# First group of a fused transformer block: other PSUM banks, other order

## The chip, the cores and the metric

The kernel runs on one NeuronCore of a Trainium2 chip. The metric is the device time of one execution in microseconds (us). Engines: PE (TensorE, matrix products into PSUM), DVE (VectorE), ACT (ScalarE), POOL (GpSimd) and SP (SyncE, which issues most transfers here). The engines run their own instruction streams in the order in which they are written, and wait for each other only by semaphores.

## The reference

One transformer block on 32 sequences of 64 tokens, 256 channels, 16 heads, float32:

```python
def _adaln(x, c, norm_w, scale_w, scale_b, shift_w, shift_b):
    sc = jax.nn.silu(c)
    shift = sc @ shift_w.T + shift_b
    scale = jnp.clip(sc @ scale_w.T + scale_b + 1.0, 0.1, 10.0)
    norm = jnp.maximum(jnp.linalg.norm(x, axis=-1, keepdims=True) * x.shape[-1] ** (-0.5), EPS)
    return x / norm * norm_w * scale[:, None, :] + shift[:, None, :]
# attention: q, k, v = split(x @ qkv_w.T); softmax(q k^T / 4, masked keys at -inf) v, then @ proj_w.T + proj_b
# mlp: x1, x2 = split(x @ w1.T + b1); silu(x1) * x2 @ w2.T + b2
x = x + attention(adaln(x, c), mask)
x = x + mlp(adaln(x, c))
```

## The kernel before

The 2048 tokens are worked on in 4 groups of 512 (8 sequences, 4 tiles of 128 tokens: two sequences a tile). A float32 product is made of three passes of a rounded float32 type: each operand is split into a high part (rounded, made by ACT) and a low part (the rest, made by DVE or POOL), and `product` runs hi*hi, lo*hi and hi*lo over two blocks of 128 channels, so a 128x512 result takes 6 matmuls (12 for both channel blocks).

PSUM is divided by hand: `ps_a` has four banks of 512 columns, `ps_c` two and `ps_m` two. The semaphores say when a bank may be written again.

The whole order is written out by hand, one function per engine, and the functions have the same names on all engines. Before the loop comes a start and `first_group`; then `stage_x(g, m)` (attention of group g beside the MLP of group m = g - 1) and `stage_y` (rest of the MLP, q, k, v of group g + 1) alternate.

- Start: SP issues the transfers in one queue: x of group 0, the vectors, weights chunk 0 in two halves (k, then q), the first copy of the mask (`mask_first_loaded`), more weights. DVE turns the mask into `mask_bias` (`masks`), makes `scale_w`, and normalises the first two tiles of x (`x_norms_first`), which PE transposes (`x_transposed(0)`, L367). PE spreads the mask to a table in `ps_c` (`mask_table`, L349), which DVE copies out (`mask_tab_copied`).
- q, k, v of group 0: `k_proj(0)` into banks 2 and 3 of ps_a, `exp_table` (four small matmuls, L338 and L339, into ps_m), `q_proj(0)` into banks 0 and 1 of ps_a, `v_proj(0)` into ps_m. ACT and DVE each place one chunk of q into `by_head` in four copies (L804, L1205), two for the first four sequences and two for the last four.
- `first_group`: group 0 has a softmax of its own kind. For each tile n: `first_scores(n)` (L413, L420), DVE's maximum (L1298), its transpose (L434), transposed scores (`scores_t`, L444, L451), exponentials on ACT, `first_p_times_v` (L471, L479), DVE's reciprocal of the sums and `o_t` (L1319, L1323), the output product (`projection`, L554) and the residual sum `x1_add` (L1365). Then each tile of x1 is normalised: squares on ACT (L884), power -1/2 on POOL (L1045), clamp on DVE (`x1_clamp`, L1379), scaling on ACT (`x1_norm`, L890); all four tiles are transposed by PE (`x1_transposed`, L562) into ps_c and become h2, the input of the MLP (L1252, L1260, and the low part L1270).
- Between these PE makes k, q and v of group 1. k goes to ps_m, q to banks 0 and 1 of ps_a, V to banks 2 and 3 of ps_a, from where ACT places it into `v_diag` (`v_placed`, eight copies, L863).
- `scores(1, t)` (L499) writes columns in all four banks of ps_a, so scores(1, 0) waits for `vdiag_built`. Then DVE masks (`scores_masked`, L1338) and takes the maximum (L1346), POOL subtracts it (`subtract_max`, L1037), ACT takes the exponential (L868), PE transposes the probabilities (`p_transposed`, L517), ACT copies them (L876), and PE sums and multiplies with V (`p_times_v`, L531, L540).
- MLP: `mlp_gate` and `mlp_up` (L310 into the two banks of ps_m), ACT's `gate_parts` (L901, L902, which free the gate bank by `gate_read`), DVE's `gate_up` (L1387, `up_read`) and `gated` (L1395), ACT's `g_first` (L908), `g_second` on DVE or POOL (L1401, L1059).

Of the kernel before, what the change touches and what calls it, by code (L numbers as in the profile page):

```python
# [12 lines left out]
P = 128  # L13
# [35 lines left out]
def block_kernel(nc, x, cond_t, mask, weights, proj_w, mod_w, vecs, rows, out):  # L49
# [3 lines left out]
    with ExitStack() as ctx:  # L53
# [174 lines left out]
        def v_bank(g, t):  # L228

            if g == 1:  # L230
                return ps_a[:, 2 + t // 2, (t % 2) * C:(t % 2 + 1) * C]
            return (ps_m if is0(g) else ps_c)[:, t // 2, (t % 2) * C:(t % 2 + 1) * C]

        def k_bank(g, c):

            return ps_m[:, c, :] if g == 1 else ps_a[:, 2 + c, :]

# [14 lines left out]
        def _(sp):  # L252
# [52 lines left out]
        def _(pe):  # L305
# [76 lines left out]
            def q_proj(g, chunks=range(CK)):  # L382
                pe.wait_ge(h1_scaled, CK * g + CK)
                if g == 1:
                    pe.wait_ge(first_exp_done, TILES)
                for c in chunks:
                    product(ps_a[:, c, :], wq, h1, slice(c * P, (c + 1) * P), slice(0, GTOK), CK).then_inc(q_done, 1)

            def v_proj(g, tiles):
                for t in tiles:  # L390
# [4 lines left out]
                    elif g == 1:  # L395
                        pe.wait_ge(x1_done, TILES)
# [88 lines left out]
            def scores(g, t):  # L485
# [7 lines left out]
                else:  # L493
                    pe.wait_ge(vdiag_built, 2 * TILES)
# [62 lines left out]
            def x1_transposed(g):  # L557
                pe.wait_ge(x1_normed, TILES * g + TILES)
                pe.wait_ge(x1_done, TILES * g + TILES)
                for c in range(CK):  # L560
                    for t in range(TILES):
                        last = pe.transpose(ps_c[:, c, t * P:(t + 1) * P], x1_nrm[:, t, c * P:(c + 1) * P], ident[:])  # L562
# [66 lines left out]
            def stage_x(g, m, more):  # L629
                lead = g == 1  # L630
                for t in range(TILES):
# [3 lines left out]
                    p_transposed(g, t)  # L635
                    mlp_up(m, a)
# [18 lines left out]
            def first_group():  # L655
# [26 lines left out]
                projection(0, 3)  # L682
                q_proj(1, (1,))
                k_proj(1, (1,))
                x1_transposed(0)
                v_proj(1, range(TILES))
                mlp_gate(0, 0)
                scores(1, 0)
                mlp_up(0, 0)
                scores(1, 1)  # L690
# [31 lines left out]
            exp_table()  # L722
# [3 lines left out]
            v_proj(0, (0, 1))  # L726
            pe.wait_ge(consts_built, 4)
# [12 lines left out]
        def _(act):  # L740
# [57 lines left out]
            def first_q_copy():  # L798
                act.wait_ge(heads_ready, 2)
                act.wait_ge(q_done, 1)  # L800
                for half in range(2):
                    seqs = slice(half * BG // 2, (half + 1) * BG // 2)
                    for e in range(2):
                        act.activation(by_head[:, 0, seqs, e, :], ps_a[:, 0, :].rearrange("p (s q) -> p s q", q=SEQ)[:, seqs],  # L804
# [42 lines left out]
            def q_copy(g, chunks=range(CK)):  # L847
                for c in chunks:
                    act.wait_ge(q_done, CK * g + c + 1)
                    act.activation(plain[:, c, :], ps_a[:, c, :], ACT.Copy).then_inc(q_copied, 1)  # L850
# [707 lines left out]
```

## Time and profile before

| | |
|---|---|
| median of 3 runs | 277.6 us |
| the runs | 274.7, 277.6, 278.24 us |
| the profiled execution | 275.41 us |
| its span, first to last instruction | 273.6 us |
| PE busy | 258.4 us (94%) |
| DVE busy | 185.0 us (68%) |
| ACT busy | 156.0 us (57%) |
| POOL busy | 98.7 us (36%) |
| mean granted clock of PE | 0.986 of full |

A granted clock of 1.00 is 2.4 GHz, 0.50 is 1.2 GHz. A busy PE isn't always a fast PE: matmuls overlap, and at the lower clock the same work is busy for longer. All times within the execution count from its first instruction.

### The profile page before, as it was taken

The numbers are of one execution on the slowest core, as the hardware profiler recorded it, in microseconds if no ns is written. First come the engines' busy times: TensorE is split into PE (matmuls) and PEld (weight loads), VectorE is DVE, ScalarE is ACT, GpSimd is POOL, SyncE is SP. The second block draws the span as 40 slices with busy tenths as digits, with TensorE's granted clock in tenths as the row PEclk, the third lists the DMA queues.
The fourth block names the chain that finished last, engine by engine and source line by source line (L and its number), as shares of the span: only waits on it lengthen the run. The fifth ranks groups of instructions, "written<-read, shape, count | busy, mean of one in ns | idle before, by whom it ended". The sixth has DMA issues, their size and how long they took to land.

```text
span 273.6 us, 7070 instructions
## 1 busy us (share of the span) xinstructions
PE 258.4 (94%) x2980; PEld 218.3 (80%) x2980; DVE 185.0 (68%) x292; ACT 156.0 (57%) x316; POOL 98.7 (36%) x96
## 2 busy tenths in 40 slices
PE   7899898988699799999999999999999999999995
PEld 7788786865577687999777889898787889988895
DVE  5664876455688786654699969564789875466653
ACT  5547574574548667445568884536566662255540
POOL 1366367402923462502324841503254532040000
PEclk9799999999799999999999999999999999999999
DMA  6943200000200000100300000100000000100002
GB/s 237 348 136 100 80 6 2 2 0 2 77 2 2 1 2 0 43 0 22 96 2 2 0 2 2 38 19 22 4 1 2 0 2 22 58 0 2 0 0 77
DMA packets 6798, 9.69 MB, mean 35 GB/s; under 512 B 1008, under 2 KB 5360, under 8 KB 6768
## 3 DMA queue, kind: packets, MB, share of 16 engines
q1 hardware_dynamic: 6480, 8.70, 9.7%
q8 instruction: 23, 0.38, 0.6%
q10 hardware_dynamic: 288, 0.56, 0.5%
q14 instruction: 7, 0.06, 0.1%
HBM read 7.15 MB, written 2.10 MB: 34 GB/s over the span
## 4 chain that ended last, share of the span: by engine, by line
PE 79%; DVE 7%; ACT 5%; issue 4%; DMA 2%; POOL 1%; SPq 1%; DVEq 0%; ACTq 0%; POOLq 0%
PE ps_m L310 26%; PE ps_m L607 12%; PE ps_a L310 11%; PE ps_c L554 4%; PE ps_a L517 3%; PE ps_c L531 2%; PE ps_a L499 2%; PE ps_c L310 2%; PE ps_a L607 2%; PE ps_c L607 2%; DMA mask_raw<-mask 2%; PE ps_a L367 1%; PE ps_c L540 1%; PE ps_c L562 1%; PE ps_a L420 1%
## 5 line engine op out<-in xcount | busy, mean ns | idle before, releaser
L310 PE MATMUL ps_m<-h_hi,w_hi 128*128 128x512 f32 x116 | 50.3, 434 | 2.2 <-ACT gate L902 1.5
L310 PE MATMUL ps_m<-h_lo,w_hi 128*128 128x512 f32 x116 | 46.1, 397 | 0.0
L310 PE MATMUL ps_m<-h_hi,w_lo 128*128 128x512 f32 x116 | 46.0, 396 | 0.0
L908 ACT ACTIVATE g_hi<-gate 128x512 fp32r<-128x512 f32 x32 | 20.3, 634 | 39.2 <-DVE gate L1395 39.2
L1037 POOL TENSOR_TENSOR s_sb<-s_sb,s_max 128x1024 f32<-128x1024 f32 x12 | 23.1, 1921 | 32.4 <-DVE s_max L1346 32.4
L1387 DVE SCALAR_TENSOR_TENSOR gate<-ps_m,vec,gate 128x512 f32<-128x512 f32 x28 | 20.9, 747 | 15.1 <-PE ps_m L310 12.4
L310 PEld LDWEIGHTS ps_m<-h_hi,w_hi 128*128 128x128 f32 x116 | 22.2, 192 | 8.3 <-ACT gate L902 1.9
L1059 POOL TENSOR_TENSOR g_lo<-gate,g_hi 128x512 fp32r<-128x512 f32 x12 | 15.9, 1324 | 35.7 <-ACT g_hi L908 35.7
L607 PE MATMUL ps_m<-w_hi,g_hi 128*128 128x256 f32 x96 | 27.8, 289 | 0.0
L607 PE MATMUL ps_m<-w_lo,g_hi 128*128 128x256 f32 x96 | 27.0, 281 | 0.0
L607 PE MATMUL ps_m<-w_hi,g_lo 128*128 128x256 f32 x96 | 27.0, 281 | 0.0
L310 PEld LDWEIGHTS ps_m<-h_hi,w_lo 128*128 128x128 f32 x116 | 22.1, 190 | 5.1
L1353 DVE RECIPROCAL sum_inv<-ps_c 128x256 f32<-128x256 f32 x12 | 21.1, 1758 | 6.2 <-PE ps_c L531 6.2
L310 PEld LDWEIGHTS ps_m<-h_lo,w_hi 128*128 128x128 f32 x116 | 22.3, 192 | 3.7
L1395 DVE SCALAR_TENSOR_TENSOR gate<-w_raw,gate 128x512 f32<-128x512 f32 x32 | 23.5, 735 | 0.9
L901 ACT ACTIVATE w_raw<-ps_m,half_b 128x512 f32<-128x512 f32 x28 | 19.0, 679 | 7.7 <-PE ps_m L310 5.5
L1045 POOL TENSOR_TENSOR x_pow<-x_ssq,neg_half 128x1 f32<-128x1 f32 x16 | 11.5, 716 | 29.2 <-ACT x_nrm L884 29.2
L902 ACT ACTIVATE gate<-ps_m,half_b 128x512 f32<-128x512 f32 x28 | 19.0, 680 | 0.0
L1054 POOL TENSOR_TENSOR y<-x,mlp_b 128x256 f32<-128x256 f32 x16 | 12.6, 793 | 17.9 <-DMA out<-y 17.9
L1401 DVE TENSOR_TENSOR g_lo<-gate,g_hi 128x512 fp32r<-128x512 f32 x20 | 14.4, 720 | 6.3 <-ACT g_hi L908 6.3
L1338 DVE SCALAR_TENSOR_TENSOR s_sb<-ps_a,exp_tab,mask_add 128x1024 f32<-128x1024 f32 x12 | 15.4, 1279 | 4.8 <-PE ps_a L499 4.8
L607 PEld LDWEIGHTS ps_m<-w_lo,g_hi 128*128 128x128 f32 x96 | 18.1, 188 | 0.2
(186 smaller groups left out, 624.6 us busy)
## 6 DMA issues: line engine op xcount, KB each, us to landing
out<-y SPq DMA_DIRECT2D x16, 128.0 KB, 1.7
x_in<-x SPq DMA_DIRECT2D x3, 512.0 KB, 3.9
gate<-weights SPq DMA_DIRECT2D x2, 512.0 KB, 5.2
y<-weights SPq DMA_DIRECT2D x2, 512.0 KB, 5.0
w_raw<-weights SPq DMA_DIRECT2D x2, 512.0 KB, 4.3
w_raw<-weights SPq DMA_DIRECT2D x3, 256.0 KB, 5.1
x<-x SPq DMA_DIRECT2D x1, 512.0 KB, 4.2
s_sb<-mod_w ACTq DMA_DIRECT2D x1, 512.0 KB, 5.0
```

What stands on the lines that cost most here:

```text
L310: last = pe.matmul(dst, lhs[a][:, k, lhs_at], rhs[b][:, k, rhs_at], start=(k == 0 and (a, b) == PARTS[0]), stop=(k == n - 1 and (a, b) == ...
L607: last = pe.matmul(dst, g_t[a][:, j, t * P:(t + 1) * P], w2[b][:, j, :], start=(j == 0 and (a, b) == PARTS[0]), stop=(j == FJ - 1 and (a, ...
L901: act.activation(gate_tanh[:, j % 2, :], bank[:, 0, :], ACT.Tanh, bias=half_b1[:, j:j + 1], scale=0.5)
L902: act.activation(gate[:, j % 2, :], bank[:, 0, :], ACT.Identity, bias=half_b1[:, j:j + 1], scale=0.5)\
L908: act.activation(g_hi[:, j, :], gate[:, j % 2, :], ACT.Copy).then_inc(g_hi_done, 1)
L1037: pool.tensor_tensor(s_v, s_v, s_max[:, t % 2, :].unsqueeze(2).broadcast_to([P, HEADS, SEQ]), ALU.subtract).then_inc(max_subtracted, 1)
L1059: pool.tensor_tensor(g_lo[:, j, :], gate[:, j % 2, :], g_hi[:, j, :].bitcast(F32), ALU.subtract)\
L1338: dve.scalar_tensor_tensor(out=heads(s_sb[:, t % 2, :]), in0=ps_spt[:, :, 0, :], scalar=exp_tab[:, 1, n:n + 1], in1=mask_add[:, n, :].unsq ...
L1353: dve.reciprocal(inv, ps_sum).then_inc(sum_inverted, 1)
L1387: dve.scalar_tensor_tensor(out=gate[:, j % 2, :], in0=bank[:, 1, :], scalar=vec[:, MLP_B1 + FJ + j:MLP_B1 + FJ + j + 1], in1=gate[:, j % 2 ...
L1395: dve.scalar_tensor_tensor(out=gate[:, j % 2, :], in0=gate_tanh[:, j % 2, :], scalar=1.0, in1=gate[:, j % 2, :], op0=ALU.add, op1=ALU.mult ...
L1401: dve.tensor_tensor(g_lo[:, j, :], gate[:, j % 2, :], g_hi[:, j, :].bitcast(F32), ALU.subtract)\
```

## The change

Five things, all before the steady part of the program.

1. SP issues the first mask transfer ahead of weights chunk 0. On POOL x_power(1) stands ahead of w_split_lo(1).
2. q of group 0 goes to ps_c (the mask table's banks, after it has been copied out). exp_table stands behind q_proj(0) and the first half of V on PE, and behind the q copies on DVE. first_scores(0) waits for the first two of the four q copies on either engine; all four are waited for by first_scores(2) and by the first transposed maximum, which also writes to ps_c.
3. In first_group DVE's clamps of tiles 0 and 1 stand behind later work; ACT's squares of tile 3 stand ahead of the copy of q chunk 0; the second k chunk of group 1 is made by PE ahead of the second q chunk, and placed by DVE (`k_copy_second`) instead of ACT.
4. The transposes of x1 of group 0 go to banks 2 and 3 of ps_a, and V of group 1 to ps_c. scores(1, 0) waits for `h2_scaled` (DVE has read the transposes) instead of `vdiag_built`, and stands between the two halves of V; scores(1, 1) stands between mlp_gate(0, 0) and mlp_up(0, 0). DVE masks them ahead of gate_up(0, 0).
5. In the first stage_x, mlp_up of tile 0 stands ahead of the transposes of the probabilities.

```diff
         def v_bank(g, t):
-            if g == 1:
-                return ps_a[:, 2 + t // 2, (t % 2) * C:(t % 2 + 1) * C]
             return (ps_m if is0(g) else ps_c)[:, t // 2, (t % 2) * C:(t % 2 + 1) * C]
+        def q_bank(g, c):
+            return ps_c[:, c, :] if is0(g) else ps_a[:, c, :]
+        def x1t_bank(g, c):
+            return ps_a[:, 2 + c, :] if is0(g) else ps_c[:, c, :]
...
             sp.dma_start(vec[:], vecs).then_inc(vec_loaded, 16)
+            sp.dma_start(mask_raw[row_tile(0), :], mask).then_inc(mask_first_loaded, 16)
             load_w(0)
-            sp.dma_start(mask_raw[row_tile(0), :], mask).then_inc(mask_first_loaded, 16)
...
             def q_proj(g, chunks=range(CK)):
+                if is0(g):
+                    pe.wait_ge(mask_tab_copied, 2)
...
             def v_proj(g, tiles):
                     elif g == 1:
-                        pe.wait_ge(x1_done, TILES)
+                        pe.wait_ge(o_done, TILES)
...
             def first_scores(n):
                 if n == 0:
-                    pe.wait_ge(q_copied, 4)
-                    pe.wait_ge(q_second_copied, 4)
+                    pe.wait_ge(q_copied, 2)
+                    pe.wait_ge(q_second_copied, 2)
+                if n == 2:
+                    pe.wait_ge(q_copied, 4)
+                    pe.wait_ge(q_second_copied, 4)
             def max_transposed(n):
                 if n == 0:
-                    pe.wait_ge(mask_tab_copied, 2)
+                    pe.wait_ge(q_copied, 4)
+                    pe.wait_ge(q_second_copied, 4)
             def scores(g, t):
                 else:
-                    pe.wait_ge(vdiag_built, 2 * TILES)
+                    pe.wait_ge(h2_scaled, CK)
...
# PE, stage_x
+                    if lead and t == 0:
+                        mlp_up(m, a)
+                        p_transposed(g, t)
+                    else:
+                        p_transposed(g, t)
+                        mlp_up(m, a)
# ACT, first_group
+                x1_squares(0, 3)
                 q_copy(1, (0,))
-                x1_squares(0, 3)
                 x1_norm(0, 3)
                 q_copy(1, (1,))
-                k_copy(1, (1,))
# POOL, start
+            x_power(1)
             w_split_lo(1)
-            x_power(1)
# DVE
+            def k_copy_second():
+                dve.wait_ge(k_done, 2 * CK)
+                for e in range(2):
+                    dve.tensor_scalar(by_head[:, 1, :, e, :], k_bank(1, 1).rearrange("p (s k) -> p s k", k=SEQ),
+                                      head_eo[:, e:e + 1], None, ALU.mult).then_inc(k_copied, 1)
```

Where things stand in a row, at three places (in the rows of the changed kernel the line numbers are those of the changed file, some 6 to 22 higher).

PE, from the k product to the first scores. Before (L310 into ps_a is first k, then q, into ps_m V; L338 and L339 are the exp table, L413 and L420 the first scores):

```order
L310 MATMUL ps_a<-h_hi,w_lo 128x512
L338 MATMUL ps_m<-ident,mask_bias 64x16
L339 MATMUL ps_m<-ident,seq_scale 64x16
...
L310 MATMUL ps_a<-h_hi,w_hi 128x512
...
L310 MATMUL ps_m<-w_hi,h_hi 128x256
...
L413 MATMUL ps_a<-mask_row,ident_r 128x128 x8
L420 MATMUL ps_a<-plain,by_head 128x64 x16
```

And now:

```order
L316 MATMUL ps_a<-h_hi,w_lo 128x512
L316 MATMUL ps_c<-h_hi,w_hi 128x512
...
L316 MATMUL ps_m<-w_hi,h_hi 128x256
...
L344 MATMUL ps_m<-ident,mask_bias 64x16
L345 MATMUL ps_m<-ident,seq_scale 64x16
...
L424 MATMUL ps_a<-mask_row,ident_r 128x128 x8
L431 MATMUL ps_a<-plain,by_head 128x64 x16
```

The exp table moved from between k and q to behind V, and q is written to ps_c.

DVE, the tail of the first group. Before (RECIPROCAL and o_t are one first_normalise_o, `x<-ps_m,x_res` is x1_add, `x_inv<-x_pow` a clamp):

```order
L1365 TENSOR_TENSOR x<-ps_m,x_res 128x256
L1379 TENSOR_SCALAR x_inv<-x_pow 128x1
L1319 RECIPROCAL sum_inv<-ps_c 128x256
L1323 TENSOR_TENSOR o_t<-ps_c,sum_inv 128x2x2x64
L1365 TENSOR_TENSOR x<-ps_m,x_res 128x256
L1379 TENSOR_SCALAR x_inv<-x_pow 128x1
L1319 RECIPROCAL sum_inv<-ps_c 128x256
```

And now, up to the h2 work:

```order
L1386 TENSOR_TENSOR x<-ps_m,x_res 128x256
L1340 RECIPROCAL sum_inv<-ps_c 128x256
L1344 TENSOR_TENSOR o_t<-ps_c,sum_inv 128x2x2x64
L1386 TENSOR_TENSOR x<-ps_m,x_res 128x256
L1400 TENSOR_SCALAR x_inv<-x_pow 128x1
L1340 RECIPROCAL sum_inv<-ps_c 128x256
L1344 TENSOR_TENSOR o_t<-ps_c,sum_inv 128x2x2x64
L1400 TENSOR_SCALAR x_inv<-x_pow 128x1
L1386 TENSOR_TENSOR x<-ps_a,x_res 128x256
...
L1217 TENSOR_SCALAR by_head<-ps_m,head_eo 128x8x64 x2
L1273 TENSOR_TENSOR h_full<-ps_a,scale_w 128x512 x2
```

The clamp of tile 0 went behind the next reciprocal and sum, that of tile 1 behind the last reciprocal, and two copies of k stand ahead of h2.

PE, from the x1 transposes to the first transposed probabilities of group 1. Before (L562 the x1 transposes, `128x256` products V, L499 the scores, products into ps_m gate and up, L517 the transposed probabilities):

```order
L562 MATMUL ps_c<-ident,x_nrm 128x128 x8
L310 MATMUL ps_a<-w_hi,h_hi 128x256
...
L310 MATMUL ps_m<-h_hi,w_hi 128x512
...
L499 MATMUL ps_a<-by_head,plain 64x2x64 x16
...
L310 MATMUL ps_m<-h_hi,w_lo 128x512
L499 MATMUL ps_a<-by_head,plain 64x2x64 x16
...
L517 MATMUL ps_a<-ident,s_sb 128x2x64 x8
```

And now:

```order
L574 MATMUL ps_a<-ident,x_nrm 128x128 x8
L316 MATMUL ps_c<-w_hi,h_hi 128x256
...
L511 MATMUL ps_a<-by_head,plain 64x2x64 x16
L316 MATMUL ps_c<-w_hi,h_hi 128x256
...
L316 MATMUL ps_m<-h_hi,w_lo 128x512
L511 MATMUL ps_a<-by_head,plain 64x2x64 x16
L316 MATMUL ps_m<-h_hi,w_hi 128x512
...
L529 MATMUL ps_a<-ident,s_sb 128x2x64 x8
```

The first scores went from behind all of V and a gate product to the middle of V, the second from behind an up product to before it, and between them and the transposes PE now has three products (up, gate, up) instead of one.

## Rows read from the trace of the kernel before

**Rows 1.** The page, 40 equal slices: granted clock of PE in tenths.

```profile
PEclk9799999999799999999999999999999999999999
```

**Rows 2.** Stretches: length, each engine's busy time and instructions, clock, DMA share, GB/s.

```profile
9.00:10.00 1.00, 0.61 (x5) 0.55 (x6) 0.90 (x4) 1.00 (x4) 0.02 (x1) 0.94 1.04 401
10.00:11.00 1.00, 1.00 (x6) 1.00 (x5) 0.08 (x1) 1.00 (x4) 1.00 (x1) 0.50 1.03 256
...
71.00:72.00 1.00, 1.00 (x8) 1.00 (x7) 1.00 (x2) 1.00 (x2) 1.00 (x3) 0.66 0.00 0
...
74.00:75.00 1.00, 1.00 (x4) 0.81 (x3) 0.37 (x1) 0.00 (x0) 1.00 (x1) 0.63 0.95 335
...
160.00:180.00 20.00, 20.00 (x168) 17.72 (x167) 14.40 (x24) 13.27 (x28) 6.75 (x9) 1.00 0.04 14
```

**Rows 3.** Chain that ended last: start us, us, what.

```profile
2.73 5.04 DMA mask_raw<-mask
...
8.99 0.36 DVE x_nrm L1241
...
15.79 2.95 PE ps_a L310 x12
...
19.08 2.96 PE ps_a L310 x12
...
22.14 1.67 DVE by_head L1205 x4
...
25.39 1.62 PE ps_m L310 x12
```

**Rows 4.** Timeline of DVE: start, us, instruction [idle before, releaser].

```profile
45.59 0.15 DVE L1379 TENSOR_SCALAR x_inv<-x_pow 128x1 f32<-128x1 f32 x1 [2.06 <-POOL x_pow L1045]
45.66 1.75 DVE L1319 RECIPROCAL sum_inv<-ps_c 128x256 f32<-128x256 f32 x1
...
64.28 1.28 DVE L1338 SCALAR_TENSOR_TENSOR s_sb<-ps_a,exp_tab,mask_add 128x1024 f32<-128x1024 f32 x1 [3.41 <-PE ps_a L499]
...
67.51 1.84 DVE L1395 SCALAR_TENSOR_TENSOR gate<-w_raw,gate 128x512 f32<-128x512 f32 x1
```

**Rows 5.** Timeline of PE, the same columns.

```profile
9.39 1.63 PE L367 MATMUL ps_a<-ident,x_nrm 128*128 128x128 f32 x8 [1.05 <-DVE x_nrm L1241]
...
24.05 0.44 PE L413 MATMUL ps_a<-mask_row,ident_r 32*128 32x128 f32 x8 [0.60 <-DVE by_head L1205]
...
43.91 0.85 PE L479 MATMUL ps_c<-s_sb,v_diag 64*32 64x64 f32 x53
...
56.22 1.09 PE L562 MATMUL ps_c<-ident,x_nrm 128*128 128x128 f32 x8 [0.59 <-ACT x_nrm L890]
...
60.92 0.50 PE L310 MATMUL ps_m<-h_hi,w_hi 128*128 128x512 f32 x1 [0.73 <-DVE h_lo L1270]
...
63.37 0.70 PE L499 MATMUL ps_a<-by_head,plain 32*64 32x128 f32 x32 [0.78 <-ACT v_diag L863]
...
70.69 1.35 PE L517 MATMUL ps_a<-ident,s_sb 128*128 128x128 f32 x8 [2.78 <-DVE s_sb L1338]
...
76.05 0.66 PE L531 MATMUL ps_c<-w_raw,head_ones 128*32 128x128 f32 x16
...
94.88 0.50 PE L310 MATMUL ps_m<-h_hi,w_hi 128*128 128x512 f32 x1 [1.47 <-ACT gate L902]
```

**Rows 6.** Timeline of ACT, the same columns.

```profile
53.83 0.58 ACT L850 ACTIVATE plain<-ps_a 128x512 f32<-128x512 f32 x1
...
60.04 3.18 ACT L863 ACTIVATE v_diag<-ps_a 64x256 f32<-64x256 f32 x8
```

**Rows 7.** Timeline of POOL, the same columns.

```profile
6.79 1.03 POOL L1025 TENSOR_TENSOR x_pow<-x_ssq,neg_half 128x4 f32<-128x4 f32 x1 [5.31 <-ACT x_nrm L765]
9.98 1.28 POOL L1065 TENSOR_TENSOR w_lo<-w_raw,w_hi 128x512 fp32r<-128x512 f32 x1 [2.16 <-DVE scale_w L1232]
...
66.90 1.91 POOL L1037 TENSOR_TENSOR s_sb<-s_sb,s_max 128x1024 f32<-128x1024 f32 x1 [11.46 <-DVE s_max L1346]
```

More of the change, by code:

```diff
@@ L386, in q_proj @@
                 for c in chunks:
-                    product(ps_a[:, c, :], wq, h1, slice(c * P, (c + 1) * P), slice(0, GTOK), CK).then_inc(q_done, 1)
+                    product(q_bank(g, c), wq, h1, slice(c * P, (c + 1) * P), slice(0, GTOK), CK).then_inc(q_done, 1)
             def v_proj(g, tiles):
@@ L561, in x1_transposed @@
                     for t in range(TILES):
-                        last = pe.transpose(ps_c[:, c, t * P:(t + 1) * P], x1_nrm[:, t, c * P:(c + 1) * P], ident[:])
+                        last = pe.transpose(x1t_bank(g, c)[:, t * P:(t + 1) * P], x1_nrm[:, t, c * P:(c + 1) * P], ident[:])
                     last.then_inc(x1t_done, 1)
@@ L634, in stage_x @@
                         mlp_gate(m, a)
-                    p_transposed(g, t)
-                    mlp_up(m, a)
+                    if lead and t == 0:
[4 more added lines that the diff above has]
+                        mlp_up(m, a)
                     if b < FJ:
@@ L682, in first_group @@
                 projection(0, 3)
+                k_proj(1, (1,))
                 q_proj(1, (1,))
-                k_proj(1, (1,))
                 x1_transposed(0)
-                v_proj(1, range(TILES))
+                v_proj(1, (0, 1))
+                scores(1, 0)
+                v_proj(1, (2, 3))
                 mlp_gate(0, 0)
-                scores(1, 0)
+                scores(1, 1)
                 mlp_up(0, 0)
-                scores(1, 1)
             def stage_y(g, m, more):
@@ L721, in _ @@
             k_proj(0)
-            exp_table()
             wait_w_lo(pe, 0)
@@ L726, in _ @@
             v_proj(0, (0, 1))
+            exp_table()
             pe.wait_ge(consts_built, 4)
@@ L803, in first_q_copy @@
                     for e in range(2):
-                        act.activation(by_head[:, 0, seqs, e, :], ps_a[:, 0, :].rearrange("p (s q) -> p s q", q=SEQ)[:, seqs],
+                        act.activation(by_head[:, 0, seqs, e, :], q_bank(0, 0).rearrange("p (s q) -> p s q", q=SEQ)[:, seqs],
                                        ACT.Copy, scale=head_eo[:, e:e + 1]).then_inc(q_copied, 1)
@@ L849, in q_copy @@
                     act.wait_ge(q_done, CK * g + c + 1)
-                    act.activation(plain[:, c, :], ps_a[:, c, :], ACT.Copy).then_inc(q_copied, 1)
+                    act.activation(plain[:, c, :], q_bank(g, c), ACT.Copy).then_inc(q_copied, 1)
             def v_placed(g, i):
@@ L858, in v_placed @@
                 for b in range(BT):
-                    bank = ps_a[:, 2 + i, :] if g == 1 else ps_c[:, i, :]
-                    src = bank[b * SEQ:(b + 1) * SEQ].rearrange("p (t j h d) -> p (t j) h d", t=2, j=PAIRS, h=2)
+                    src = ps_c[b * SEQ:(b + 1) * SEQ, i, :].rearrange("p (t j h d) -> p (t j) h d", t=2, j=PAIRS, h=2)
                     dst = v_diag[:, 2 * i:2 * i + 2].rearrange("p t j b h d -> p (t j) b h d")
@@ L1204, in first_q_copy @@
                     for e in range(2):
-                        dve.tensor_scalar(by_head[:, 1, some, e, :], ps_a[:, 1, :].rearrange("p (s q) -> p s q", q=SEQ)[:, some],
+                        dve.tensor_scalar(by_head[:, 1, some, e, :], q_bank(0, 1).rearrange("p (s q) -> p s q", q=SEQ)[:, some],
                                           head_eo[:, e:e + 1], None, ALU.mult).then_inc(q_second_copied, 1)
@@ L1285, in adaln2 @@
                     dve.wait_ge(h1_lo_done, CK * (g + 2))
-                adaln(g, ps_c, x1t_done, h2_scaled, h2_full)
+                adaln(g, ps_a[:, 2:4] if is0(g) else ps_c, x1t_done, h2_scaled, h2_full)
             def h2_second(g):
@@ L1446, in first_group @@
                 x1_add(0, 0)
-                x1_clamp(0, 0)
                 first_normalise_o(2)
                 x1_add(0, 1)
+                x1_clamp(0, 0)
+                first_normalise_o(3)
                 x1_clamp(0, 1)
-                first_normalise_o(3)
                 x1_add(0, 2)
@@ L1455, in first_group @@
                 x1_clamp(0, 3)
+                k_copy_second()
                 adaln2(0, True)
@@ L1459, in first_group @@
                 scores_max(1, 0)
+                scores_masked(1, 1)
                 gate_up(0, 0)
                 gated(0, 0)
-                scores_masked(1, 1)
                 scores_max(1, 1)
@@ L1502, in _ @@
             mask_rows()
-            exp_table()
             x_clamp(1)
@@ L1506, in _ @@
             first_q_copy()
+            exp_table()
             first_group()
```

## The prediction

> **What bounds the kernel now.** I read the page first, for the engines and the clock: the granted clock of TensorE (PE) is below full in just two of the 40 slices, the second and the eleventh [rows 1]. Then the table by stretches: from 76 us on PE has hardly a gap (20.00 busy of 20.00 us between 160 and 180) [rows 2]. So the whole program after about 76 us is a full PE queue, and whatever lets PE reach that point earlier moves the end by as much, if nothing behind it gives it back. What can be gained lies before 76 us, where the change is. There I read the chain that ended last, then each engine's timeline. Three places stand out. First, the start: the chain goes through the transfer of the mask, which is issued at 2.73 and lands at 7.77, then DVE's mask work, scale_w and x_nrm, and so to PE [rows 3]. Second, 15.8 to 24.1 us: the k product (2.95 us, to 18.74), the small matmuls of the exp table (to 19.08), the q product (2.96 us), then PE waits while DVE places q (1.67 us) [rows 3]. Third, 44 to 76 us: DVE waits 2.06 us for POOL's x_pow in front of a clamp, with a ready reciprocal behind it [rows 4]; PE waits 0.73 us for h_lo, 0.78 us for the V blocks, 2.78 us for the softmax of the first tile of group 1 [rows 5]. After that last wait the granted clock is half, 1.2 GHz instead of 2.4, until about 74.7 us [rows 2].
>
> **1. The mask first in SP's queue.** It is issued two issues earlier, some 0.9 us (both halves of the first weights are issued between). DVE then does its mask work about 0.9 us earlier, provided the landing moves with the issue. The next thing due is POOL's x_pow, done at 6.79 + 1.03 = 7.82 [rows 7], which would let x_nrm start near 8.15 instead of 8.99: up to 0.84 us. PE has another limit here: from 9.9 us its clock is half [rows 2], until about 13.3, and work pulled into that stretch goes half as fast, which leaves about 0.5 of the 0.84 if the fall stays where it is. I take 0.7, bounds 0 (the mask lands no earlier) and 0.84. The price is that the k weights land about 0.5 us later. They are covered: POOL, which needs them next after ACT's split, stands waiting for DVE's scale_w until 9.98 [rows 7]. POOL's x_power(1) moves ahead of one weight split; 1.0 us for that split is hidden, since the v product that needs it starts some 3 us after the split is done. I cost it at nothing.
>
> **2. From the k product to the first scores.** Before, 15.79 to 24.05. After, the same PE work without a wait: k 2.95, q 2.96, half of v at most 1.62 (the other half of v took that) and the table 0.34 (18.74 to 19.08) [rows 3], 7.9 us against 8.26. DVE's first two of four q copies take half of 1.67 [rows 3] and end before PE is through v and the table, so the wait of 0.60 in front of the first scores goes [rows 5]. The four copies that now write from ps_c need the mask table copied out (the new wait), and DVE does that before PE is through k. Gain 0.5, bounds 0.3 and 0.6. The later waits for all four copies (third scores, first transposed maximum) come over 2 us after the copies end. From here to 44 us nothing is edited; the pieces are a chain of DVE, ACT and PE that starts from the first scores, so I carry 0.7 + 0.5 = 1.2 us through.
>
> **3. Clamps and copies.** All times in parts 3 and 4 are on the clock of before, without the 1.2 us. DVE's clamp(0,0) held the third reciprocal from 44.8, where the third PV ends (43.91 + 0.85) [rows 5], to 45.66 [rows 4]. Without it the reciprocal starts 0.86 us earlier, and o_t, the fourth PV (0.8, since the k product ahead of it on PE ends then), the last projections and x1_add(0,2) with it. The clamp of tile 0 now comes 1.8 us later, and with it x1_norm(0,0) and the squares of tile 1 on ACT: that branch gains only about 0.3, but is 2 us ahead of where tile 2 needs the engines. Tiles 2 and 3: the add of tile 2 comes about 0.85 earlier; its squares wait on ACT for the norm of tile 1 (0.5), leaving 0.65; on the last tile ACT no longer does q_copy (0.48 to 0.58, at 53.83) ahead of its squares [rows 6], another 0.5. So x1_transposed(0) starts at 55.0 instead of 56.22: 1.2 us, bounds 0.8 (the q copy was hidden) and 1.3 (PE itself, which has the k and q products until 54.7). The second k chunk is now placed by DVE, from 54.45, in two pieces whose elements took the DVE q copies 1.67 [rows 3]; larger pieces should come to about 1.4, so it ends at 55.8 to 56.1, as the first transposes do: 0.3 us on the path at worst.
>
> **4. Scores of the next group in free banks.** This is the large term. V of group 1 used to lie in the score banks, so scores(1,0) stood behind the two v_placed of ACT, 3.18 us from 60.04 [rows 6], and started at 63.37 [rows 5]. Now it needs k and q copied (56.1) and DVE's two h2 products out of ps_a (57.1), and PE reaches it after half of V at 57.4. The masked scores follow right behind DVE's h_lo, at 59.7 instead of 64.28, and POOL subtracts the maximum at 62.3 instead of 66.90 [rows 4, 7]. The exponentials, then after the gate activations on ACT, end at about 65.3. In the meantime PE has v, gate, scores, up, gate and, new, up(0,1) ahead of the transposes, and is through with them at about 66.5. So the 2.78 us wait goes whole, the 0.78 goes, of the 0.73 (h_lo) some 0.3 stays, and a wait of about 0.1 for gate_read remains: 3.9 us. And without that hole I expect no fall of the clock after it: 3.4 us at 1.2 GHz is 1.7 us of lost work. Together 5.6. Against it: the shared SBUF port of DVE and POOL. In the trace one gated (L1395) took 1.84 us against 0.69 while POOL subtracted [rows 4, 7]; now it falls into POOL's x_bias, four pieces of about 0.8, and its g_hi stands ahead of the next gate on ACT. I take 0.3 for that, bounds 0 and 1.15. Gain 5.3. The sum at the first p_times_v (76.05 before [rows 5]) is 0.7 + 0.5 + 1.2 + 5.3 = 7.7 us.
>
> The Trainium skill (SBUF — State Buffer, section "Who interferes with whom") says that a DVE instruction with both inputs in SBUF and a GpSimd one that reads SBUF exclude each other for a whole instruction. The trace agrees: the stretched one ends 0.54 us after the subtraction. The rule speaks against the change, since POOL's queue now stands beside DVE's gate work; by it the worst is one whole subtraction of 1.91 instead of my 1.15.
>
> **The sum.** The profiled execution took 275.4 us (span 273.6 and 1.8 around it); less 7.7 is 267.7. The median of before is 277.6, 2.2 above it, the lowest 274.7, near it. I don't know what the slower runs had more of. If it is another fall of the clock in a hole, the change removes such holes; if not, the result is 269.9. I forecast **268.5**.
>
> **The rivals.** (a) *The first fall of the clock goes too.* PE stood idle 1.05 us ahead of the x transposes [rows 5], and the fall came at 9.9 [rows 2]. With x_nrm 0.84 earlier that hole is about 0.2 us. Without the fall PE no longer sets the k product, DVE's h1 chain does, about 2.1 us earlier than before instead of 0.7: total 9.1, time 267. The narrow modulation matmuls before the hole, which stay, speak against it. The Trainium skill (TensorE: Matmul & The Clock Gate, section "Part 4: PE-mode transpose") says that transposes do not count as busy for the clock; by that rule the fall stays and the sum is as above. Chance 0.2. (b) *Part of part 4 is given back in stage_x(1).* POOL's own queue goes from the subtraction through x_bias (3.24) and y_bias (1.2) to the second subtraction; that starts at 62.3 + 1.9 + 3.2 + 1.2 = 68.5, ends 70.4, just when ACT wants it (70.5). With two stretched pieces of 1.15 it is 2.3 us late: 270.5 to 272, about 271. It decides only if both fall on the path. Chance 0.2. (c) *Within 2%, the change does not do what it says:* scores(1,0) still waits, because the second k chunk on DVE or h2 comes late, and the hole before the first transposes of probabilities remains. Then only 0.7 + 0.5 + 1.2 stay: 275. Against it, each wait of scores(1,0) ends by 57.1. Chance 0.07. (d) *Slower:* the clock. Each fall costs 1.7 us, and gaps of PE of 1.05 and 2.78 us preceded the two seen; a third of 1.47 us, at 93.4, had none behind it [rows 5]. Should the new order open holes so that five more falls come than before, the gain is gone; 2% slower needs eight. The packed queue from 76 us on speaks against it. Chance 0.02: 283 us. The forecast as such has 0.51.
>
> **How the numbers follow.** The measurement can tell about 2% from no change, 5.6 us: faster means below 272.0. The low end is (a) with the larger bounds, 264.5; the high end takes in (b), 272. The forecast and (a) are faster (0.71), (b) mostly (0.15 of 0.2), (c) not: faster 0.86, same 0.12, slower 0.02.
>
> **What would show it.** Part 1: x_nrm near 8.15 and the mask landing near 6.9. Part 2: no wait of PE for DVE's q copies. Part 3: no gap of over 1 us on DVE before the third reciprocal, x1 transposes about 2.4 us earlier than 56.22. Part 4: scores(1,0) ahead of V's placing, the first p_times_v near 68.4, no slice of low clock near 70 us. Wrong would be: the second fall of the clock still there, a gap of PE before the transposes of probabilities, or a shift at 76 us that is lost again by 120 us.

## The result

The changed kernel takes 265.7 us in the median of 4 runs (264.8 to 268.95), the kernel before, measured beside it, 277.9 us (274.7 to 279.2). The ratio is 0.959, with a 95% interval of 0.953 to 0.966. The forecast was 268.5 us, between 264.5 and 272. The profiled execution took 265.23 us against 275.41: 10.2 us less, where the sum had said 7.7. The ratios here and below leave out the slowest executions of either kernel.

The page of the changed kernel: the span, PE's busy time, and the granted clock in 40 slices.

```profile
span 263.4 us, 7071 instructions
PE 254.9 (97%) x2980; PEld 215.8 (82%) x2980; DVE 185.9 (71%) x294; ACT 154.6 (59%) x314; POOL 99.1 (38%) x96
PEclk9999999999999999999999999999999999999999
```

Both falls of the clock that [rows 1] shows are gone. The timeline of PE of the changed kernel, at the places of [rows 5] and at the start of the k product (start, us, instruction, idle time before it and its releaser):

```profile
8.48 1.14 PE L373 MATMUL ps_a<-ident,x_nrm 128*128 128x128 f32 x8 [0.15 <-DVE x_nrm L1262]
...
13.64 0.47 PE L316 MATMUL ps_a<-h_hi,w_hi 128*128 128x512 f32 x1 [0.33 <-DVE h_lo L1291]
...
21.04 0.44 PE L424 MATMUL ps_a<-mask_row,ident_r 32*128 32x128 f32 x8
...
52.18 1.09 PE L574 MATMUL ps_a<-ident,x_nrm 128*128 128x128 f32 x8 [0.24 <-ACT x_nrm L906]
...
54.63 0.69 PE L511 MATMUL ps_a<-by_head,plain 32*64 32x128 f32 x32
...
63.39 1.03 PE L529 MATMUL ps_a<-ident,s_sb 128*128 128x128 f32 x8
...
65.97 0.67 PE L543 MATMUL ps_c<-w_raw,head_ones 128*32 128x128 f32 x16
...
84.81 0.50 PE L316 MATMUL ps_m<-h_hi,w_hi 128*128 128x512 f32 x1 [1.47 <-ACT gate L918]
```

Set against [rows 3, 5], the k product is 2.1 us earlier, the first scores 3.0, the x1 transposes 4.0, the first p_times_v 10.1, and the product after the 1.47 us hole 10.07. From the first p_times_v to the end the two kernels need nearly the same: 263.4 - 65.97 = 197.4 and 273.6 - 76.05 = 197.6 us. So nothing was given back behind 76 us, and the whole difference between these two profiles was made before it. PE's queue is as full there as it was; the row of 100 us in the middle of the program (columns as in [rows 2]):

```profile
100.00:200.00 100.00, 100.00 (x1069) 84.77 (x1068) 71.66 (x102) 61.40 (x122) 36.09 (x34) 1.00 0.06 17
```

DVE and POOL at the places of [rows 4, 7]:

```profile
42.04 1.76 DVE L1340 RECIPROCAL sum_inv<-ps_c 128x256 f32<-128x256 f32 x1 [1.52 <-PE ps_c L491]
...
56.74 1.28 DVE L1359 SCALAR_TENSOR_TENSOR s_sb<-ps_a,exp_tab,mask_add 128x1024 f32<-128x1024 f32 x1
...
61.57 0.94 DVE L1416 SCALAR_TENSOR_TENSOR gate<-w_raw,gate 128x512 f32<-128x512 f32 x1
```

```profile
59.35 1.91 POOL L1052 TENSOR_TENSOR s_sb<-s_sb,s_max 128x1024 f32<-128x1024 f32 x1 [7.95 <-DVE s_max L1367]
...
65.62 2.35 POOL L1052 TENSOR_TENSOR s_sb<-s_sb,s_max 128x1024 f32<-128x1024 f32 x1
```

The third reciprocal no longer stands behind POOL's power and the clamp. DVE still has a gap of 1.52 us in front of it, but now it waits for PE: the forecast's sign "no gap of over 1 us" did not come true, while the reason for the old gap is gone. The gated (DVE's last step of the gate, with both inputs in SBUF) that took 1.84 us takes 0.94.

### The profile page after: what moved, and what is told of

Same layout as the page of the kernel before. It is cut to its first block, busy times and chain, and to the rows that moved or that the text cites. A ratio compares the mean times of both kernels' runs of the same rounds, so it can differ in the third digit from the quotient of the medians.

```text
span 263.4 us, 7071 instructions
## 1 busy us (share of the span) xinstructions
PE 254.9 (97%) x2980; PEld 215.8 (82%) x2980; DVE 185.9 (71%) x294; ACT 154.6 (59%) x314; POOL 99.1 (38%) x96
## 3 DMA queue, kind: packets, MB, share of 16 engines
HBM read 7.15 MB, written 2.10 MB: 35 GB/s over the span
## 4 chain that ended last, share of the span: by engine, by line
PE 86%; DVE 5%; ACT 3%; issue 3%; POOL 1%; DVEq 0%; POOLq 0%; ACTq 0%
PE ps_m L316 29%; PE ps_m L619 13%; PE ps_a L316 9%; PE ps_c L316 5%; PE ps_c L566 4%; PE ps_a L529 3%; PE ps_a L511 3%; PE ps_c L543 3%; PE ps_a L619 2%; PE ps_c L619 2%; PE ps_c L324 2%; PE ps_c L552 2%; PE ps_a L431 1%; PE ps_a L373 1%; DVE sum_inv L1374 1%
## 5 line engine op out<-in xcount | busy, mean ns | idle before, releaser
L316 PE MATMUL ps_m<-h_lo,w_hi 128*128 128x512 f32 x116 | 45.5, 393 | 0.0
L1416 DVE SCALAR_TENSOR_TENSOR gate<-w_raw,gate 128x512 f32<-128x512 f32 x32 | 22.9, 715 | 0.9
L619 PEld LDWEIGHTS ps_m<-w_hi,g_hi 128*128 128x128 f32 x96 | 18.1, 188 | 0.2
```

Source lines behind the costliest of these rows:

```text
L316: last = pe.matmul(dst, lhs[a][:, k, lhs_at], rhs[b][:, k, rhs_at], start=(k == 0 and (a, b) == PARTS[0]), stop=(k == n - 1 and (a, b) == ...
L619: last = pe.matmul(dst, g_t[a][:, j, t * P:(t + 1) * P], w2[b][:, j, :], start=(j == 0 and (a, b) == PARTS[0]), stop=(j == FJ - 1 and (a, ...
L1416: dve.scalar_tensor_tensor(out=gate[:, j % 2, :], in0=gate_tanh[:, j % 2, :], scalar=1.0, in1=gate[:, j % 2, :], op0=ALU.add, op1=ALU.mult ...
```

## The experiments

**The clock has to be told apart first.** Executions of one program differ here by up to 2.6%, and most of it follows the mean granted clock that each execution records. The 49 executions of the kernel before that were measured beside the experiments: 274.8 to 275.1 us at 0.986 to 0.988 (16), 276.5 at 0.981 (5), 277.5 to 278.5 at 0.975 (15), one each of 273.5 at 0.994 and 272.4 at 0.998. One stretch of about 3.4 us at 1.2 GHz lowers the mean by 0.006; from one of these groups to the next the time grows by 1.1 to 1.6 us. A smaller lot takes longer without such a record: 277.6 at 1.000 (1) and 278.9 to 279.5 at 0.993 and 0.994 (9). One of 275.8 at 0.993 fits neither lot. Two profiles show why some take longer. In that of experiment p2_firstq, whose page reads full clock in every slice, the narrow products of the modulation took 3.60 us (3.59 in that of fill_both):

```profile
6.27 3.60 PE L330 MATMUL ps_m<-cond,s_sb 128*128 128x32 f32 x16
9.68 1.95 PE L371 MATMUL ps_a<-ident,x_nrm 128*128 128x128 f32 x8
```

In the profiled execution of the kernel before the first of these rows reads:

```profile
6.33 2.01 PE L326 MATMUL ps_m<-cond,s_sb 128*128 128x32 f32 x16 [0.17 <-DMA s_sb<-mod_w]
```

So in those executions PE ran at the lower clock, with nothing in the record. I call that a cold start. It has a profile only in these two; every other execution is counted as one by its time and mean clock alone. I compare each experiment with the kernel before both by its ratio and at equal mean clock and like start. The second is finer, but it often has one to three executions on a side, and the 273.5 us at 0.994 stands alone. It also leaves out what a change does to the clock itself.

**Each part alone, put into the kernel before.** Part 1:

```diff
             sp.dma_start(vec[:], vecs).then_inc(vec_loaded, 16)
+            sp.dma_start(mask_raw[row_tile(0), :], mask).then_inc(mask_first_loaded, 16)
             load_w(0)
-            sp.dma_start(mask_raw[row_tile(0), :], mask).then_inc(mask_first_loaded, 16)
...
+            x_power(1)
             w_split_lo(1)
-            x_power(1)
```

> The kernel before with part 1 alone (mask transfer ahead of the weights, x_power(1) ahead of a weight split). Theory (the clock): with the hole of PE ahead of the x transposes down from 1.05 to about 0.2 us, the first fall of the clock goes, k_proj starts near 13.6 as in the changed kernel instead of 15.8, and the time falls by 2.1 us (0.8%). Rival (the forecast as written, sum without rival a): the fall stays, k_proj starts near 15.0, gain 0.7 us.

Ratio 0.990 (0.982 to 0.998). At 0.994 it took 272.7 against 273.5, at 0.987 274.2 and 274.5 against 274.8 (the one at just this clock): 0.2 to 0.8 us. The one execution with a cold start was no faster than those of before (279.4). Its PE timeline and its stretches:

```profile
8.36 1.69 PE L367 MATMUL ps_a<-ident,x_nrm 128*128 128x128 f32 x8 [0.17 <-DVE x_nrm L1241]
...
14.68 0.50 PE L310 MATMUL ps_a<-h_hi,w_hi 128*128 128x512 f32 x1
```

```profile
8.00:10.00 2.00, 1.83 (x11) 1.66 (x11) 0.92 (x5) 2.00 (x6) 1.06 (x1) 0.70 1.08 387
10.00:12.00 2.00, 2.00 (x21) 1.77 (x21) 2.00 (x4) 0.38 (x2) 0.21 (x1) 0.50 0.99 324
```

The hole of 1.05 us is down to 0.17, and the clock fell all the same, from 8.8 us on instead of 9.9. The theory that the fall needs this hole does not hold; the rival does: about 0.7 us.

Part 2 is the second item of the change (q_bank, the exp table's place, the halved waits), as the diff of the change shows it.

> The kernel before with part 2 alone (q of group 0 in the mask table's banks, exp table behind V, half of the q copies waited for). Theory: first scores start 0.5 to 0.9 us earlier than 24.05 and the end moves by as much, 0.7 us. Rival: DVE's maximum chain takes it back before 44 us, gain 0.

Ratio 1.002 (0.997 to 1.008): this alone can't be told from nothing. At equal clock: 274.0 and 274.5 against 274.8 to 275.1 at 0.986 to 0.988, 275.9 against 276.5 at 0.981, and 276.6 (at 0.998) against 277.6 (at 1.000) with a cold start. That is 0.5 to 1.0 us each time, as expected. But four of its ten executions lie at 0.963 to 0.969, lower than any of the 49 of before. That cancels the gain in the ratio, and ten executions can't say whether it is chance or whether this part alone brings falls.

Part 3 is the third item: clamps, ACT's order, the second k chunk on DVE.

> The kernel before with part 3 alone (clamps of tiles 0 and 1 later, squares of tile 3 ahead of the q copy, second k chunk placed by DVE). Theory: the x1 transposes start near 55.2 instead of 56.22, gain 1.0 us at the end, since scores(1,0) still waits for V's placing, which follows h2 by the same distance. Rival: ACT's h2 and V placing hide all of it, gain 0.

Ratio 1.000 (0.994 to 1.006), at equal clock 272.4 against 273.5, 273.7 and 273.8 against 274.8, 276.8 against 277.9: 1.1 us, three times. The first scores stood 0.3 us earlier in this profile than in the one of before (23.77), the x1 transposes 1.6 (54.65), the first p_times_v 1.6 (74.46): 1.3 us came with the clamps and stayed. It is the forecast's 1.2.

Part 4, and parts 4 and 5 together. Part 5 is this, in the first stage_x:

```diff
-                    p_transposed(g, t)
-                    mlp_up(m, a)
+                    if lead and t == 0:
+                        mlp_up(m, a)
+                        p_transposed(g, t)
+                    else:
+                        p_transposed(g, t)
+                        mlp_up(m, a)
```

> The kernel before with part 4 alone (x1 transposes in ps_a, V in ps_c, scores of group 1 earlier, second masked scores ahead of the gate). Theory: the holes of 0.78 and 2.78 us and the second fall of the clock go; gain 4.5 to 5.5 us, against 6.0 measured in the changed kernel together with the up product ahead of the transposes, which is left as before here. Rival: without the rest of the change ACT (second k chunk, then h2, then V's placing) is late, the hole before the transposed probabilities stays above 1 us and the gain is under 3 us.

> The kernel before with parts 4 and 5. Theory: part 5 adds 0.9 us to the 3.5 us of part 4 at equal clock, 269.3 at a clock of 0.994, since it takes away a hole of 0.8 us before the first projection of group 1, not the one before the transposed probabilities. Rival: part 5 only helps where the rest of the change is in, and parts 4 and 5 together give 3.5.

p4_banks: ratio 0.984 (0.974 to 0.993). At equal clock 270.2 and 270.3 against 273.5, 274.1 against 277.9, 274.1 against 277.6: 3.2 to 3.8 us. p45: ratio 0.976 (0.966 to 0.986), at equal clock 269.0 against 273.5, 272.9 against 277.9, 273.4 against 277.6: 4.1 to 5.0. So part 4 brings about 3.5 us without the clock, and part 5 about 1 us more. The 4.5 to 5.5 us expected of p4_banks counted the second fall in: its profile, which lacks that fall, is 5.1 us shorter than that of before (268.5 against 273.6), about 0.3 of it from an earlier start. Where the gain comes from stands in the PE timeline of p4_banks:

```profile
66.37 1.09 PE L519 MATMUL ps_a<-ident,s_sb 128*128 128x128 f32 x8 [0.21 <-ACT s_sb L870]
...
74.25 1.13 PE L556 MATMUL ps_c<-w_pr,o_t 128*128 128x256 f32 x4 [0.79 <-DVE o_t L1359]
```

The 2.78 us wait for the softmax is down to 0.21 with part 4 alone. A new wait of 0.79 us stands in front of the first projection of group 1: DVE's gate work for the up product is late there, and with it the reciprocal behind it. Part 5 gives DVE that product earlier; the next experiment shows what this avoids.

**Part 5 undone in the changed kernel.**

> The changed kernel with part 5 undone (transposed probabilities ahead of mlp_up again in the first stage_x). Theory: PE then waits for the exponentials, which end near 62.4, from 60.8 on: 1.5 us of hole come back, 1.0 to 1.5 us slower. Rival: ACT's copies and the next gate_read set the pace, 0.

At 0.994 it took 266.9 to 267.0 in two executions and 267.7 in a third, the changed kernel 265.9 to 266.6 at 0.993 and 0.994: about 1 us slower. The fourth, the profiled one, took 266.1 at 1.000. Its timeline of PE shows the same wait as in p4_banks:

```profile
65.96 0.67 PE L543 MATMUL ps_c<-w_raw,head_ones 128*32 128x128 f32 x16
...
70.07 1.13 PE L566 MATMUL ps_c<-w_pr,o_t 128*128 128x256 f32 x4 [0.78 <-DVE o_t L1374]
```

The first p_times_v starts at 65.96, as in the changed kernel (65.97). From there to the end this kernel needs 198.3 us instead of 197.4. My theory expected 1.5 us of hole before the transposes; 0.23 came. The size was nearly right, the place was wrong. The cause stands on DVE and POOL. With part 5 undone:

```profile
65.48 2.35 DVE L1412 SCALAR_TENSOR_TENSOR gate<-w_raw,gate 128x512 f32<-128x512 f32 x1
67.75 1.74 DVE L1370 RECIPROCAL sum_inv<-ps_c 128x256 f32<-128x256 f32 x1
...
65.38 1.90 POOL L1048 TENSOR_TENSOR s_sb<-s_sb,s_max 128x1024 f32<-128x1024 f32 x1
```

And in the changed kernel:

```profile
65.23 0.97 DVE L1416 SCALAR_TENSOR_TENSOR gate<-w_raw,gate 128x512 f32<-128x512 f32 x1
...
66.73 1.76 DVE L1374 RECIPROCAL sum_inv<-ps_c 128x256 f32<-128x256 f32 x1 [0.53 <-PE ps_c L543]
```

Without part 5, POOL's second subtraction starts 0.10 us ahead of the gated, which then takes 2.35 us and ends 0.55 us after the subtraction; in the kernel before the same pair ended 0.54 us apart [rows 4, 7]. The reciprocal, o_t and PE's projection come late by it. With part 5 the gated starts first and takes 0.97, and the subtraction is the one that is stretched, to 2.35 us, with no loss on PE. p4_banks has the collision too (gated 69.67 to 72.02, subtraction 69.57 to 71.47). So what part 5 is worth is one collision of DVE and POOL avoided.

**Part 1 undone in the changed kernel.**

> The changed kernel with part 1 undone (mask transfer and x_power(1) back where they were). Theory (clock): the hole of 1.05 us and the fall at 9.9 come back, 2.1 us slower than the changed kernel. Rival (0.84 us of transfer alone): 0.7 us slower.

266.85 to 267.04 us at 0.993 and 0.994, against 265.9 to 266.6: 0.8 us slower, not 2.1. (The one execution with a cold start, 270.8, is level with the changed kernel's, 270.9.) The rival holds again.

**The clock by itself.** Warming products into the holes of the kernel before, whose output stays as it is:

```diff
             modulation()
+            keep_warm(3, ps_c[:, 0, 0:P])
             x_transposed(0)
...
+                    if lead and t == 0:
+                        keep_warm(9)
                     p_transposed(g, t)
```

> The kernel before with three more 128-column warming products (about 0.85 us) in PE's 1.05 us hole ahead of the x transposes, nothing else. Theory (the hole makes the clock fall): no low clock between 9.9 and 13.3 us, k_proj starts about 0.9 us earlier (DVE's h1 chain then sets it, at 14.9 instead of 15.8), gain 0.9 to 1.2 us. Rival (the narrow modulation products before the hole make it fall, or the fall comes by the phase of the run): the fall stays, gain 0.

> As fill_first, and nine warming products (about 2.6 us) in the 2.78 us hole before the first transposed probabilities. Theory: the second fall goes too, which saves 1.7 us on top; together 2.6 to 2.9 us less than the kernel before. Rival: the second fall does not depend on the hole, gain as fill_first.

fill_first has the first edit alone: ratio 0.997 (0.991 to 1.002). Three of its ten executions lay at 0.986 to 0.988, seven at 0.992 or above (four of these, at 276.7 to 277.1 us, I count as cold starts); none lay at 0.975 or 0.981, where 20 of the 49 of before lie. Its profiled execution had no fall at all, with the second hole still open: the clock was full from 68 to 72 us, around this row.

```profile
69.74 1.06 PE L517 MATMUL ps_a<-ident,s_sb 128*128 128x128 f32 x8 [2.79 <-DVE s_sb L1339]
```

So the 2.79 us hole does not bring a fall in every execution either. fill_both: ratio 0.992 (0.987 to 0.996), median 273.7 against 277.6 us. Seven of ten executions are at 1.000 (four of them, at 275.1 to 275.6 us, cold) and three at 0.992 to 0.994. Twelve idle products, which compute nothing, save about 2 us by the ratio; at 0.992 to 0.994 they save nothing (273.2 to 274.0 against 273.5), so the gain is the clock's. Both theories of this pair are half right: at 0.988 or lower lie 36 of 49 executions of before, 3 of 10 of fill_first and none of 10 of fill_both, so the holes make falls more frequent; but neither hole decides one.

**The changed kernel once more.**

> The changed kernel itself once more, with more runs, to compare executions of equal mean granted clock. Theory (two shares: a gain at equal clock, and fewer falls of the clock): at equal clock it is 7.4 us below the kernel before (272.4 against 265.0 at 0.998, 273.5 against 266.15 at 0.994, 276.5 against 268.95 at 0.981), and its executions lie mostly at 0.994 to 1.0, those of before mostly at 0.975 to 0.988. Rival (the whole gain is the edits): the distance at equal clock is 10 to 11 us.

267.8 us in the median of 6 (265.9 to 270.9), ratio 0.967 (0.958 to 0.975). With the first four that makes ten executions, and at equal clock:

| mean clock | before, us | changed, us | less |
|---|---|---|---|
| 0.998 | 272.4 | 264.8, 265.2 | 7.4 |
| 0.993 to 0.994 | 273.5 (and the odd 275.8) | 265.9, 266.0, 266.2, 266.6 | 7.4 |
| 0.981 | 276.5 (5) | 269.0, 269.1, 269.2 | 7.4 |
| 1.000, cold start | 277.6 | 270.9 | 6.7 |

The distance at equal clock is 7.4 us, as the theory had it; it was formed on the first four executions, and the six new ones bear it out. What the medians show beyond it, 3 to 5 us, goes with fewer falls: 36 of 49 executions of before lie at 0.988 or lower, three of the ten of the changed kernel, and none of the 14 of u1_mask_back, u5_up_back and fill_third, which differ from it little.

The profile of this second series has a fall in its start, from 7.8 us on, and the k product at 14.46 instead of 13.64. PE has no gap from 6.3 us on, but waited 0.95 us for `mod_w` just before:

```profile
6.32 2.25 PE L332 MATMUL ps_m<-cond,s_sb 128*128 128x32 f32 x16 [0.95 <-DMA s_sb<-mod_w]
8.42 1.97 PE L373 MATMUL ps_a<-ident,x_nrm 128*128 128x128 f32 x8
...
14.46 0.50 PE L316 MATMUL ps_a<-h_hi,w_hi 128*128 128x512 f32 x1
```

So of the 2.1 us at the k product in the first profile about 1.3 (15.72 - 14.46) are there with a fall in either execution, and about 0.3 of that is the late start of the one profile of before: the four experiments that keep the old start and have a profile with this fall reach the k product at 15.35 to 15.45. The other 0.8 us is luck of the first profile.

What goes with the fall can be read across the profiles, at the 20 warming matmuls that open the program:

```profile
1.53 3.84 PE L324 MATMUL ps_c<-ident 128*128 128x128 f32 x20 [1.53 <-POOL ident L1032]
...
1.52 4.63 PE L324 MATMUL ps_c<-ident 128*128 128x128 f32 x20 [1.52 <-POOL ident L1032]
```

The first row is from this profile, the second from the changed kernel's first. In seven profiles they took 3.84 to 4.44 us, PE then waited 0.23 to 0.95 us for `mod_w`, and the clock fell between 7.8 and 9.0 us in all seven. In the other seven they took 4.63 or 4.64 us; of these only the kernel before fell early, at 9.9 us, one fell at 13.6 (fill_third), three had no fall in the start (the changed kernel, u5_up_back, fill_first), and two were the cold ones. So the fall goes with how the execution began, which nothing in the change touches. Whether the faster opening or the wait behind it brings the fall, no run tells.

**Two tries to go further.** POOL's g_second ahead of x_power at t = 1 of every stage_x:

```diff
+                    g_second(m, 2 * t + 1)
                     if more and t == 1:
                         x_power(g + 1)
-                    g_second(m, 2 * t + 1)
```

> The changed kernel with POOL's second g_second of stage_x ahead of x_power (t = 1), to shorten the 1.47 us hole of PE at 84.8, which ends a chain through x_power (1.0 us) and g_lo (1.7). Theory: the gate product starts 0.5 to 1.0 us earlier and the end with it, 264.2 at equal clock. Rival: DVE's x_clamp, which stands ahead of gate_up, comes 0.7 us later and takes it back: 0.

Ratio 0.969 (0.960 to 0.979), no better: 267.0 at 0.994 against 265.9 to 266.6, 270.0 at 0.981 against 269.1, and 271.4 with a cold start against 270.9. The trace shows why. PE's timeline of pool_swap, the first and third p_times_v of group 1, and a product in group 2:

```profile
71.31 0.66 PE L543 MATMUL ps_c<-w_raw,head_ones 128*32 128x128 f32 x16
...
89.96 0.66 PE L543 MATMUL ps_c<-w_raw,head_ones 128*32 128x128 f32 x16
...
152.06 0.72 PE L316 MATMUL ps_m<-h_hi,w_hi 128*128 128x512 f32 x1 [2.02 <-ACT gate L918]
...
159.72 0.66 PE L543 MATMUL ps_c<-w_raw,head_ones 128*32 128x128 f32 x16
```

In group 1 the hole of 1.47 us is gone, and the third p_times_v follows the first after 18.65 us instead of 20.44. In group 2, where PE had no hole, the same edit opens one of 2.02 us, with a fall of the clock behind it in this execution. The hole comes from DVE's queue there:

```profile
146.66 0.63 DVE L1393 TENSOR_SCALAR x_inv<-x_pow 128x4 f32<-128x4 f32 x1 [1.06 <-POOL x_pow L1040]
...
147.97 2.21 DVE L1416 SCALAR_TENSOR_TENSOR gate<-w_raw,gate 128x512 f32<-128x512 f32 x1
```

DVE's x_clamp waits 1.06 us for POOL's later power, as the rival had it, and the gated behind it then falls on POOL's subtraction (147.74 to 149.64) and takes 2.21 us, where the same one took 0.69 in the changed kernel. So theory and rival both came true, in different groups: the gain of 1.8 us is real and lost again in the next group. The swap in group 1 alone was not tried.

Four warming products in the same hole of the changed kernel:

> The changed kernel with four warming products in the 1.47 us hole before the gate product of the third tile of group 1. Theory (holes bring the falls that are left): fewer executions with a clock under 0.998, same time at equal clock, median 0 to 1 us lower. Rival: the falls that are left come from the start, nothing changes.

Ratio 0.961 (0.954 to 0.969). One execution at 0.999 (264.9), three at 0.994 (266.1 to 267.0), two with a cold start (270.8, 271.1). That differs from the changed kernel's ten only in that none lies at 0.981; with six executions it settles nothing. Its profile has its fall from about 13.6 us, behind a gap of 0.33 us.

## Why the prediction was right, and where not

**What bounds.** Right. The stretch behind the first p_times_v takes 197.4 to 197.6 us in both kernels and in the profiles of nine experiments, so each microsecond before it is worth one at the end. The three others lose something behind that point: p4_banks and u5_up_back 0.9 us (198.4 and 198.3) by the late projection, pool_swap 2.2 us (199.6).

**Part 1, 0.7 us.** Right in size: 0.2 to 0.8 alone, 0.8 when undone. DVE starts on the mask at 6.53 (landing forecast for 6.9), x_nrm at 8.07 (forecast 8.15).

**Part 2, 0.5 us.** In the profile PE needed 7.4 us from the k product to the first scores (13.64 to 21.04) where I had 7.9, and 8.3 before (15.72 to 24.05), a gain of 0.9; alone 0.5 to 1.0. My own terms, 8.26 less 7.9, make 0.4 and not the 0.5 that I took. I priced half of V at 1.62 us, from the other half, which stands behind the scores and starts slowly; in its new place, behind q, it takes 1.5. The k and q products are shorter than 2.95 and 2.96 as well: 2.82 and 2.72. No wait for the q copies is left, as forecast.

**Part 3, 1.2 us.** Right: 1.0 in the profile (4.04 at the transposes, less 3.01 at the first scores), 1.1 at equal clock, three times. The second k chunk took DVE 1.40 us, as put.

**Part 4, 5.3 us with part 5 and one fall of the clock.** In the profile 6.0; at equal clock parts 4 and 5 bring about 4.5. With 1.7 for the fall taken off, my sum had 3.6 for them: the term is 0.9 too small. Two pieces of it are seen. PE has no wait for h_lo, nor one for gate_read, where I had left 0.4. And the 0.3 taken off for the port of DVE and POOL never reached PE: two gated took 0.94 and 0.97 us, 0.25 and 0.28 more than the usual 0.69, but PE has no wait between 52.2 and 72 us. The remaining 0.2 is open. The fall was priced about right: from the start of these transposes to the first p_times_v PE needs 5.36 us with the fall (70.69 to 76.05) and 3.77 without (69.74 to 73.51 in fill_first), 1.6 us. What my sum did not have is that part 5 keeps the large collision at the port away; u5_up_back shows it, 1.66 us on one gated (2.35 against 0.69), beyond the bound of 1.15. Nothing came back in stage_x(1), where rival (b) had put 2.3 us, but it was close: POOL's second subtraction ran from 65.62 to 67.97, and ACT's exponential, next in ACT's queue behind its own gate work, started at 68.00.

**The clock.** I had 1.7 us for the second fall, as if it were a matter of that hole. The runs show falls as something met with a frequency: holes raise it, none sets it. That the median of before lay 2.2 us above the profiled execution was a hint that I read rightly ("another fall of the clock"; by the mean clocks, 0.975 against 0.986, about two more). The forecast of 268.5 put itself between the two cases, 267.7 and 269.9. The first four executions came out below both, at 265.7, the next six at 267.8. So that the number fits has a part of luck in it: the terms at equal clock were 1.4 us too small together, and how many falls an execution meets was never priced.

**Rival (a)** gave the number at the k product, 2.1 us, by a cause that did not hold. In the first profile the first fall was gone and DVE's h_lo set the k product at 13.64, just as the rival had it; yet p1_mask had the fall with a hole of 0.17 us in front of the transposes, and the second series had it with none there. What decides the first fall remains open. The narrow products ahead of it and the transposes are there in every kernel measured, with the fall and without; what differs is how the execution began. Rivals (c) and (d) did not come.

The sum at equal clock is 0.7 + 0.5 + 1.2 + 3.6 = 6.0 as forecast, 7.4 as measured; the single parts at equal clock, 0.6 + 0.7 + 1.1 + 4.5, make 6.9. The 0.5 us between the two is within what single executions at one clock differ by (0.4 us at 0.986 to 0.988, 1.0 at 0.975).

## What to carry to other kernels

When an engine's queue is gapless behind some point, cost a change by how much earlier that point is reached, and read there, not at the end, what each piece was worth. A bank is a queue too: scores that shared banks with a V that ACT had to place started 7.15 us behind the x1 transposes instead of 2.45, and giving V another pair of banks, with the order that this allows, was worth 3.5 us, nearly half of the gain at equal clock. Where two engines share a port, the order of two instructions decides which is stretched: look at who starts first before moving one. And compare executions at equal mean clock before a gain below 1% is called nothing: two of the parts here had ratios of 1.00 and were worth about 0.7 and 1.1 us there. But such a comparison leaves out what the change does to the clock, so count the falls as well.

## What was not expected of the hardware

- The granted clock in the record can read full while PE runs at the lower one: 3.60 us for the modulation against 2.01 us, at a recorded 1.00 in both (p2_firstq, before). It was seen at the start of an execution. Executions that I count as of that kind took 5 to 6 us more than others of nearly the same recorded clock: 277.6 at 1.000 against 272.4 at 0.998 before, 270.9 against 265.0 after.
- The clock fell at the start with PE idle for 0.17 us or not at all in front of the x transposes (p1_mask, again; idle 0.40 and 0.95 us some 2 us earlier), and it stayed full behind a hole of 2.79 us (fill_first). A single profile does not tell which hole costs a fall.
- In all seven profiles in which the 20 opening matmuls took 3.84 to 4.44 us the clock fell between 7.8 and 9.0 us; in none of the seven in which they took 4.63 or 4.64 us is a fall recorded before 9.9 us.
- Beside POOL's subtraction of 1.90 us a gated of DVE took 1.84 to 2.35 us instead of 0.69 and ended 0.54 or 0.55 us after it (read in before, p4_banks, u5_up_back and pool_swap). Where the gated started first (the changed kernel), it took 0.97 and the subtraction 2.35.
- In one execution of pool_swap the lower clock held in the start from about 8.8 us to 22.4 us, with PE busy nearly all the time.
